# A four-layer graph network on one core: smaller projection matmuls, scatters released per four tiles, loads ahead of clearing, one norm step fewer

### What is the reference?

```python
def _layernorm(x, axis=-1, eps=1e-05):
    m = jnp.mean(x, axis=axis, keepdims=True)
    v = jnp.var(x, axis=axis, keepdims=True)
    return (x - m) / jnp.sqrt(v + eps)
...
h = jnp.maximum(_layernorm(x, axis=-1), 0.0)
x = x + _L0_gnn_ref(h, node_vec1, src, dst, edge_attr_4, edge_attr_12, ...)
h = jnp.maximum(_layernorm(x, axis=-1), 0.0)
x = x + _L1_gnn_ref(h, edge_index, edge_attr_32, ...)
h = jnp.maximum(_layernorm(x, axis=-1), 0.0)
x = x + _L2_gnn_ref(h, edge_index, edge_attr_4, ...)
h = jnp.maximum(_layernorm(x, axis=-1), 0.0)
x = x + _L3_gnn_ref(h, edge_attr_16, edge_attr_4, ...)
...
# layers 0 and 3 project node features by a 64x64 matrix for the scalars and one
# 32x32 matrix for each of the three components of the vectors:
s = x0 @ Ws * z / np.sqrt(Ws.shape[0])
v = jnp.einsum('nuc,uw->nwc', x1, Wv) * z[:, :, None] / np.sqrt(Wv.shape[0])
...
# all layers gather node rows by one end of each edge and sum messages by the other:
ns = jax.ops.segment_sum(mid_s, edge_dst, num_segments=N) * inv
```

### What was edited?

Four parts. A projection's weights are block diagonal, with a cut at feature 128; instead of two accumulating matmuls over all columns, one matmul now makes the columns 0 to 127 of each destination from features 0 to 127, and one the columns 128 to 159 from features 128 to 159. In the sorting stage VectorE converts and hands over positions for every four tiles, one step later, and waits for the free buffer at the first group of a chunk; GpSimd waits before every four tiles. In the two sums of layers 1 and 2 the credits that let loads and gathers begin are given before the clearing. The norm's scaling and clipping are one instruction (clipping first).

```diff
@@ stage_sort
                 v.done(nc.vector.memset(hots[:, 0, SETS, :], 0.0))
+                v.done(nc.vector.memset(pos[:, 1, :, TPC - SETS:TPC], 0.0))
@@
+                    def hand_over(l):
+                        k, at = l // PER % 2, slice(l % PER * SETS, (l % PER + 1) * SETS)
+                        nc.vector.tensor_copy(pos_i[:, k, :, at], pos[:, k, :, at]).then_inc(pos_ready, 1)
+
                     def step(first, c, l, ahead, last):
                         g, r, k, n = first + l, l % 4, l // PER % 2, l % PER
                         dve.wait_ge(placed, g * 2 + 2)
+                        if n == 0:
+                            dve.wait_ge(sent, c + (l // PER + 1))
                         if ahead + AHEAD < last:
                             onehots(g + AHEAD, (r + AHEAD) % 4)
                         place(g, r, k, n, 0)
                         if ahead + AHEAD - 1 < last - 1:
                             count(g + (AHEAD - 1), (r + AHEAD - 1) % 4)
+                        dve.wait_ge(placed, g * 2 + 4)
+                        hand_over(l - 1)
                         place(g, r, k, n, 1)
-                        if n == PER - 1:
-                            dve.wait_ge(sent, c + (l // PER + 1))
-                            dve.wait_ge(placed, g * 2 + (2 + SETS))
-                            nc.vector.tensor_copy(pos_i[:, k, :, :], pos[:, k, :, :]).then_inc(pos_ready, 1)
@@
                         step(ROUNDS * ROUND, ROUNDS * 4, l, l, PER)
+                    dve.wait_ge(placed, NG * 2 + 4)
+                    hand_over(PER - 1)
@@ GpSimd, scatter
-                        pool.wait_ge(pos_ready, c + 1)
-                        pool.sem_inc(pool_seen, 1)
                         pool.wait_ge(rows_built, c + 3)
                         pool.sem_inc(pool_seen, 1)
                         for t in range(TPC):
+                            if t % SETS == 0:
+                                pool.wait_ge(pos_ready, c * PER + (t // SETS + 2))
+                                pool.sem_inc(pool_seen, 1)
@@ stage_norm
-                v.link(nc.vector.tensor_tensor(square[:, :, :], centred[:, :, :], over(rstd), ALU.mult))
-                v.link(nc.vector.tensor_scalar(H[:, :, :], square[:, :, :], 0.0, None, ALU.max))
+                v.link(nc.vector.scalar_tensor_tensor(H[:, :, :], centred[:, :, :], 0.0, over(rstd), ALU.max, ALU.mult))
@@ stage_project
-                    nc.tensor.matmul(out[k][:, 0:W], ht1[k][:, :], W1[:, 0:W], start=True, stop=False)
-                    nc.tensor.matmul(out[k][:, 0:W], ht2[k][:, :], W2[:, 0:W], start=False, stop=True).then_inc(projected, 1)
+                    by_dest = lambda t, cols: t[:, 0:W].rearrange("p (n d) -> p n d", d=D)[:, :, cols]
+                    nc.tensor.matmul(by_dest(out[k], slice(0, P)), ht1[k][:, :], by_dest(W1, slice(0, P)), start=True, stop=True)
+                    nc.tensor.matmul(by_dest(out[k], slice(P, D)), ht2[k][:, :], by_dest(W2, slice(P, D)), start=True, stop=True).then_inc(projected, 1)
@@ stage_node_sums, VectorE (before the first memset; was behind the last)
+                dve.sem_inc(built, QB)
@@ stage_node_sums, TensorE
+                pe.sem_inc(outer, QB)
                 pe.wait_ge(cleared, 1)
-                pe.sem_inc(outer, QB)
@@ stage_pair_sums, VectorE (ScalarE's wait for cleared goes too)
+                for s in (built, scaled, summed):
+                    dve.sem_inc(s, AHEAD)
                 nc.vector.memset(p_sum[:, :, :, :], 0.0)
                 nc.vector.memset(acc[:, :, :], 0.0).then_inc(half_added, 1)
                 dve.wait_ge(half_added, 1)
-                for s in (built, scaled, summed):
-                    dve.sem_inc(s, AHEAD)
-                dve.sem_inc(cleared, 1)
```

More of the change, by code:

```diff
@@ L1320, in _ @@
                 dve.sem_inc(cleared, 1)
-                dve.sem_inc(built, QB)
                 with dve.Fori(0, ITERS // 2) as i:
@@ L1599, in stage_pair_sums @@
         pay_in, xg_in = [sem(f"pay_in{k}") for k in range(AHEAD)], [sem(f"xg_in{k}") for k in range(AHEAD)]
-        built, scaled, summed, added, cleared, pool_seen, pe_seen, sp_seen = (
-            sem(n) for n in ("built", "scaled", "summed", "added", "cleared", "pool_seen", "pe_seen", "sp_seen"))
+        built, scaled, summed, added, pool_seen, pe_seen, sp_seen = (
+            sem(n) for n in ("built", "scaled", "summed", "added", "pool_seen", "pe_seen", "sp_seen"))
         assert LEAD_C == BANKS * HALVES and QUADS % AHEAD == 0 and QUADS * QUAD * P <= ROWS_S
@@ L1630, in _ @@
             def _(act):
-                act.wait_ge(cleared, 1)
                 with act.Fori(0, ITERS) as it:
```

### What does the profiler show before the change?

How to read it: one execution, slowest core, us unless ns; L and a number is a source line. 1 busy time by engine, 2 the same in 40 slices (tenths; PEclk the granted TensorE clock), 3 DMA queues, 4 the chain that set the end, 5 groups by cost and what they waited for, 6 DMA issues and landing times. The chain is left out here.

```text
span 11893.6 us, 249543 instructions
## 1 busy us (share of the span) xinstructions
PE 8785.1 (74%) x62786; PEld 6128.9 (52%) x62787; DVE 8795.3 (74%) x26209; ACT 4487.7 (38%) x15002; POOL 7695.5 (65%) x12520
## 2 busy tenths in 40 slices
PE   4655555199995676666677767588888888888887
PEld 2111111067774444444444433277777777777776
DVE  8977777378884444443555569588999889999997
ACT  0000000056662111111222200177767777776775
POOL 1777777657774777772677700077777777777775
PEclk9777777589996888886899989699999999999998
DMA  4111111023332333331333367100000000000000
GB/s 138 28 28 31 28 28 27 13 62 77 77 77 49 76 76 76 76 76 34 91 91 90 85 116 140 24 22 21 22 21 21 21 21 21 21 22 21 21 22 21
DMA packets 901065, 597.78 MB, mean 50 GB/s; under 512 B 654029, under 2 KB 831011, under 8 KB 898312
## 3 DMA queue, kind: packets, MB, share of 16 engines
q0 software_dynamic: 235616, 359.73, 12.0%
q1 hardware_dynamic: 650440, 197.82, 9.2%
q10 hardware_dynamic: 14624, 35.51, 0.8%
HBM read 512.98 MB, written 79.56 MB: 50 GB/s over the span
## 5 line engine op out<-in xcount | busy, mean ns | idle before, releaser
L1278 POOL DMA_INDIRECT l1s_node_rows<-node_table,l1s_edge_rows x1216 | 1310.6, 1078 | 467.0 <-issue 366.4
L1624 POOL DMA_INDIRECT l2s_node_rows<-node_table,l2s_edge_rows x864 | 858.1, 993 | 513.9 <-issue 262.7
L557 POOL DMA_INDIRECT rows_by_src<-row_s,pos_i x812 | 788.2, 971 | 467.8 <-issue 467.5
L837 POOL DMA_INDIRECT l_source_rows<-node_table,l_edge_rows x880 | 879.8, 1000 | 291.6 <-issue 208.1
L2307 POOL DMA_INDIRECT l_source_rows<-node_table,l_edge_rows x866 | 854.2, 986 | 300.9 <-issue 192.2
L535 PE MATMUL rank<-onehots_and_before,lower_h 128*128 128x427 f16 x812 | 363.7, 448 | 915.7 <-DVE onehots_and_before L490 852.9
L557 POOL DMA_INDIRECT rows_by_dst<-row_d,pos_i x812 | 787.9, 970 | 267.4 <-issue 267.4
L490 DVE TENSOR_REDUCE onehots_and_before<-onehots_and_before 128x427 f16<-128x2135 f16 x202 | 861.4, 4264 | 0.0
L1389 ACT COPY l1s_outer<-l1s_p_outer 128x1024 f32<-128x1024 f32 x304 | 307.6, 1012 | 1447.9 <-PE l1s_p_outer L1363 1320.1
L1360 PE MATMUL l1s_p_outer<-l1s_edge_by_node,l1s_node_rows 128*64 128x128 f32 x4864 | 402.4, 317 | 608.1 <-DMA l1s_node_rows<-node_table,l1s_edge_rows 593.4
L1309 DVE TENSOR_TENSOR l_sums_s<-l_sums_s,l1s_p_sums_s 128x8 f32 x1280 | 207.3, 162 | 726.7 <-PE l1s_p_sums_v L1343 587.0
(11 more groups left out here) (546 smaller groups left out, 28989.7 us busy)
## 6 DMA issues: line engine op xcount, KB each, us to landing
l_xv_by<-h_turned_l SPq DMA_DIRECT2D x120, 320.0 KB
l_source_rows<-node_table,l_edge_rows POOLq DMA_INDIRECT x1746
l_xs_by<-h_turned_l SPq DMA_DIRECT2D x40, 640.0 KB
l1s_edge_rows<-rows_by_src SPq DMA_DIRECT2D x1216, 19.5 KB
l1s_node_rows<-node_table,l1s_edge_rows POOLq DMA_INDIRECT x1216
rows_by_src<-pad_rows_s ACTq DMA_DIRECT2D x16, 1053.0 KB
l2s_edge_rows<-rows_by_src SPq DMA_DIRECT2D x216, 78.0 KB
l_edge_rows<-rows_by_dst SPq DMA_DIRECT2D x220, 72.0 KB
```

The lines of the kernel that those rows point to most:

```text
L557: pool.indirect_dma_start(rows_, bass.IndirectOffsetOnAxis(ap=pos_i[:, k, o, t:t + 1].bitcast(U32), axis=0), tile[:, k, t, :], None).then_ ...
L837: pool.indirect_dma_start(xg[k][:, s, :], None, K["table0"], bass.IndirectOffsetOnAxis(ap=pay[k][:, s, D_SRC:D_SRC + 1].bitcast(U32), axis ...
L1278: pool.indirect_dma_start(xg[q][:, s, :], None, table, bass.IndirectOffsetOnAxis(ap=pay[q][:, s, S_DST:S_DST + 1].bitcast(U32), axis=0)).t ...
L1624: pool.indirect_dma_start(xg[k][:, s, :], None, table, bass.IndirectOffsetOnAxis(ap=pay[k][:, s, S_DST:S_DST + 1].bitcast(U32), axis=0)).t ...
```

### How long did it take before?

| what | us |
|---|---|
| kernel before, median of 3 runs (11911.71 to 11928.06) | 11916.89 |
| profiled execution, its own time | 11895.75 |
| its span in the trace | 11893.6 |
| VectorE, GpSimd, TensorE busy | 8795.3, 7695.5, 8785.1 |
| scatters by source and by destination, busy (1624 of them) | 788.2, 787.9 |
| layer 1's sums: clearing on VectorE, first to last (L1312 to L1318) | 3748.3 to 3767.5 |
| layer 2's sums: clearing on VectorE (L1687, L1688) | 5683.9 to 5700.7 |

### What was expected?

Each stretch had its own limit: GpSimd in sorting and sums, TensorE in projections. Savings of 42 (sorting) - 8 (waits) + 63 (projections) + 9 (norm) + 30 (sums) = 136 us gave 11781 us, range 11748 to 11835.

### What happened to the run time?

Change in run time: -1.6%.

Five runs of the changed kernel had a median of 11729.97 us (11721.36 to 11747.77), five of the kernel before 11916.4 us (11911.71 to 11928.06): a ratio of 0.9844, 95% interval 0.9831 to 0.9857. That is 186 us less, where 136 us less was forecast.

A forecast was written before the change was run, and what follows sets the result against it.

The forecast's parts named there:

- The earlier first scatter: Sorting stage: first scatter starts at 194.3 us instead of 237.0, GpSimd stays the slower engine, and 42 us are saved.
- The price of the waits: Sorting stage: six more waits in each of 29 chunks lie on GpSimd's path, costing 8 us (estimated 0.05 us each).
- the price of a column: Projections: TensorE is the limit, 320 columns fewer save 1.08 us a block; 67 us over three projections, 63 kept.
- Sums and norm: Layers 1 and 2: clearings beside first loads and gathers save about 30 us; norm's last step, in four stages, saves 9 us.
- The way to the other side: Sorting stage: GpSimd stalls 0.7 us at each of 203 hand-overs, 142 us come back, kernel takes 11922 us; no separate chance.

### Why was the prediction wrong?

**The outcome.** The kernel became 186 us faster (0.9844), not 136, and lay 18 us below the lower end of the range. Run alone, the sorting part gave 67.6 us, the projections 82.7 us and the sums 33.9 us; the norm's removed step is 4 x 2.24 = 9 us in the trace. They add up to 193 us, near the 186. In the profiled pair the gain was 174 us: 76 from the projections, 63 from scatters that start earlier and run at an even pace, 39 and 9 from the sums and the norm, less 13 elsewhere. That is 38 more than forecast. The difference lies in the pace of the scatters (28 us: 8 us of loss that did not come, 20 us of gain that was not in the forecast), the projections (13 us, from TensorE's clock) and the sums (9 us), less 13 us lost elsewhere.

**The earlier first scatter: right.** The forecast was that GpSimd could start when the first four tiles' positions are ready, at 194.3 us in place of 237.0, and that VectorE stays ahead of it. It started at 194.1 us.

**The price of the waits: the first step that failed.** The forecast took 8 us for six more waits in each of 29 chunks. GpSimd's idle time at issue was not larger: about 0.30 us lay between two scatters before and after, at every fourth tile too. Waits that were already met cost nothing that shows here: six in each of 29 chunks, and the idle time in the scatters' stretch stayed at 515 us.

**An even pace of the scatters: not in the forecast, 20 us.** The sum took the scatters' own pace, 2.58 us a pair, as fixed. It was not: in the kernel before, 163 of 1624 scatters were stretched to between 1.0 and 1.18 us by VectorE's one-hot instructions; in the changed kernel 2 were, and the scatters' busy time fell by 20.5 us. Now VectorE, which has time, mostly waits for the scatters. A small copy in each of VectorE's steps, such as the hand-over brings, is enough for that: a kernel that has only an idle copy in each step and hands nothing over earlier takes 2070.5 us from first scatter to last in place of 2089.9 and is 24 us faster. That the copy works by shifting the moment at which the instructions meet is argued and not shown: two more idle copies in the changed kernel, which were expected to bring long scatters back, left 5 of them. The Trainium skill (SBUF — State Buffer, the section Who interferes with whom) says that VectorE in its two-port modes and GpSimd exclude each other from a shared pair of ports, and that whoever issues first holds it for the whole instruction. The traces agree that the one there first holds up the other (1.14 us scatters, 0.47 us one-hot instructions), but not for a scatter's whole length: 327 one-hot instructions that started in its first 0.45 us ran unhindered, and the 124 that started 0.45 to 0.60 us into it were late. No run shows which mode the one-hot instructions used. The Trainium skill's page also infers that tensor_tensor does not hold up the writing of descriptors. That is not borne out here: one-hot rows made by tensor_tensor stretched scatters to 2.29 us. But a scatter also reads its positions from SBUF, and that read may be what suffers; the two were not separated.

**Projections: the second step that failed, the price of a column.** The forecast took it as given that TensorE is the limit, which held, and priced a column at the rate of the rows before, which is that of the lower clock, 1.2 GHz: 27 us in each wide projection (two of 320 columns), 13.5 in the narrow one (160), less 4. At that clock the wide one gained 24.1 us (75.9 to 51.8) and the narrow one 9.2 us (48.9 to 39.7), so columns alone were worth 57 us, 6 under the 63. The three gained 76.1 us, so the other 19 us are the clock: in the kernel before TensorE was busy for all 76 us of a wide projection at a granted clock of 0.50. In the changed kernel's two profiles it rose to 1.00 within three of the four wide projections (33.3, 46.3 and 38.9 us), and in one it did not (51.8 us); with two idle copies added to the changed kernel it did in one and not in the other (38.7 and 51.9 us). With the projections alone it rose in both (37.0 and 36.1 us). In the runs it turned on the matmuls that use 32 of the 128 rows: with the 32-row matmul cut alone the wide projections took 34.5 and 34.3 us, with the 128-row one cut alone 73.0 us each at 0.50, and with nothing cut and the 32-row matmul padded by zeros to 128 rows 34.0 and 34.4 us. So the forecast's unspoken premise failed, that the clock and with it the price of a column stay what they were: the change altered which matmuls fill TensorE, and the clock rose in most of the wide ones. When it rises was not explained: in the same projection it came 9 to 39 us after the first matmul. The Trainium skill (TensorE: Matmul & The Clock Gate, What's actually happening) says that activity releases the clock and that its busy state is 2.4 GHz; by that 76 us of unbroken matmuls should have run at it, and here they ran at half (0.50 granted); with the 32 rows padded to 128, matmuls as unbroken reached 2.4 GHz in 3 to 4 us.

**Sums and norm: right, the sums somewhat low.** The clearings of 19.2 and 16.8 us came to lie beside loads and gathers; with this part alone 20.0 and 17.6 us went before the first gather, and 33.9 us in all, against 30; in the profiled pair it was 38.7 us. The norm's 9 us are as forecast.

**What came back.** 13 us of the profiled pair's gain were lost elsewhere, 10 of them in layer 3's edges (4143.9 to 4153.7 us). GpSimd's product instruction there grew from 596 to 606 ns on average, 8.7 us in all, but not in every profile with the long stage; the cause stays open.

**The way to the other side.** The fear was that GpSimd stalls at each of 203 hand-overs because VectorE now waits for the buffer before a chunk. VectorE did wait there, 10 and 17 us by turns at a chunk's start, and GpSimd never for longer than at the other scatters, so nothing came back.

### What carries over to other kernels?

Where one engine's instructions set the pace, look at the spread of their lengths and not only at their mean or median: a tenth of them stretched by another engine's bursts is time that a tiny, even useless, instruction on the engine with time to spare can return, as it did here (20 us). Before a matmul stretch is priced by columns, read its granted clock. At 0.50 with TensorE busy throughout, try what fills more rows before cutting columns, since padding 32 rows to 128 by zeros brought more (108 us) than halving the columns (83 us), and both together the most (two wide projections of 76 us each became 25).

### What did the runs show of the hardware that was not expected?

- TensorE, busy without a gap for 73 to 76 us with alternate matmuls of 128 and 32 rows, was granted 0.50 of its clock all the time, in each of the twelve wide projections of the six profiles with uncut, unpadded 32-row matmuls or only the 128-row one cut. With the same columns on 128 rows it was granted 1.00 3 to 4 us after the first matmul.
- A scatter's length of 0.96 us grows to as much as 1.18 us when one-hot instructions of 16 bits run beside it and to 2.29 us beside tensor_tensor with 32-bit inputs. In the other order it is VectorE's instruction that grows, from 0.32 to 0.47 us; the tensor_tensor form was hardly ever the one that waited (1 of them late by over 0.06 us between 600 and 912 us, with 33 scatters over 0.98 us).
- Kernels with the same sorting stage repeat its length to about 1 us (2069.4, 2069.4, 2069.7, 2069.9, 2069.4), while the wide projections of the changed kernel took anything from 33 to 52 us.
